# A twelve-stage decoder kernel: an engine for a copy, the place of a product, and the order of the last additions

**Profiler page.** How to read it: one execution, slowest core, us unless ns; L and a number is a source line. 1 busy time by engine, 2 the same in 40 slices (tenths; PEclk the granted TensorE clock), 3 DMA queues, 4 the chain that set the end, 5 groups by cost and what they waited for, 6 DMA issues and landing times.

```text
span 2223.2 us, 34366 instructions
## 1 busy us (share of the span) xinstructions
PE 1971.4 (89%) x11629; PEld 1549.7 (70%) x11629; DVE 1085.4 (49%) x2029; ACT 784.4 (35%) x2868; POOL 458.5 (21%) x502
## 2 busy tenths in 40 slices
PE   7999988987979968997999889999879966888997
PEld 6999975545655544665888878889769953555674
DVE  4444545764236755644555544444331135665443
ACT  2222225764136742223555422222223322653221
POOL 0111132132011101111343301111012210111772
PEclk9999998997989988998999999999879986888999
DMA  9000000000020001103000030000045544000333
GB/s 305 1 0 0 0 21 24 1 1 1 0 97 1 1 1 43 40 2 152 1 0 0 0 152 1 0 0 1 22 159 173 187 145 129 1 1 24 98 102 114
DMA packets 38327, 111.39 MB, mean 50 GB/s; under 512 B 7214, under 2 KB 20726, under 8 KB 32118
## 3 DMA queue, kind: packets, MB, share of 16 engines
q1 hardware_dynamic: 31494, 91.54, 12.0%
q0 software_dynamic: 6720, 18.36, 2.6%
HBM read 97.56 MB, written 12.32 MB: 49 GB/s over the span
## 4 chain that ended last, share of the span: by engine, by line
PE 79%; DVE 10%; issue 5%; ACT 4%; POOL 1%; DMA 1%; DVEq 0%; SPq 0%; POOLq 0%; ACTq 0%
PE bank L420 12%; PE bank L477 8%; PE bank L429 5%; PE bank L1430 5%; PE bank L466 4%; PE bank L1583 4%; PE bank L442 4%; PE bank L1594 4%; PE bank L692 3%; PE bank L1930 3%; PE bank L1334 2%; PE bank L1409 2%; PE bank L751 2%; ACT work L876 2%; PE bank L381 2%
## 5 line engine op out<-in xcount | busy, mean ns | idle before, releaser
L420 PE MATMUL bank<-work,arena_a 128*128 128x256 f32 x1024 | 234.6, 383 | 2.4 <-issue 1.8
L374 POOL TENSOR_TENSOR work<-work,small 128x512 f32<-128x512 f32 x98 | 101.9, 1040 | 642.2 <-DVE small L368 642.2
L420 PEld LDWEIGHTS bank<-work,arena_a 128*128 128x128 f32 x1024 | 196.4, 192 | 30.3 <-issue 2.2
L876 ACT ACTIVATE work<-bank,small 128x128 f32<-128x128 f32 x512 | 180.1, 382 | 71.1 <-DVE small L703 71.0
L605 ACT ACTIVATE work<-bank 128x512 f32<-128x512 f32 x96 | 57.3, 597 | 397.1 <-PE bank L466 397.1
L362 ACT ACTIVATE work<-bank,small 128x128 f32<-128x128 f32 x392 | 138.8, 366 | 166.3 <-DVE small L355 166.3
L692 PE MATMUL bank<-ident,work 128*128 128x128 f32 x768 | 111.7, 293 | 31.3 <-ACT work L876 11.5
L703 DVE TENSOR_REDUCE small<-bank 128x8 f32<-128x1024 f32 (+1 forms) x96 | 117.3, 1223 | 38.2 <-PE bank L751 22.7
L692 PEld LDWEIGHTS bank<-ident,work 128*128 128x128 f32 x768 | 91.9, 150 | 55.9 <-issue 22.8
L477 PE MATMUL bank<-arena_a,work 128*128 128x256 f32 x512 | 127.4, 393 | 1.4 <-ACT work L605 1.4
L466 PE MATMUL bank<-work 128*128 128x128 f32 x768 | 106.7, 283 | 17.0 <-issue 14.0
(11 more groups left out here) (353 smaller groups left out, 3862.2 us busy)
## 6 DMA issues: line engine op xcount, KB each, us to landing
arena_a<-in_fc SPq DMA_DIRECT2D x23, 1028.0 KB, 5.0
arena_b<-in_fc SPq DMA_DIRECT2D x8, 1024.0 KB, 13.1
arena_a<-pairs SPq DMA_DIRECT2D x24, 256.0 KB, 5.5
arena_a<-in_w13e SPq DMA_DIRECT2D x4, 1408.0 KB
arena_a<-in_codes SPq DMA_DIRECT2D x8, 384.0 KB, 3.2
arena_a<-in_scales SPq DMA_DIRECT2D x8, 384.0 KB, 3.7
arena_b<-in_w2e SPq DMA_DIRECT2D x2, 1408.0 KB
arena_a<-in_wq SPq DMA_DIRECT2D x4, 512.0 KB, 10.9
```

Of the source, the lines that this page charges most:

```text
L374: pool.tensor_tensor(probs, probs, rsum[:, r, 0:nh].unsqueeze(2).to_broadcast([P, nh, w]), ALU.mult).then_inc(probs_ready.sem, 1)
L420: last = pe.matmul(PJ[n][:, j * nt:(j + 1) * nt], w[:, k, h * P:(h + 1) * P], v[:, k, :], start=(k == 0), stop=(k == DC - 1))
L876: last = act.activation(PRP[u % 2][:, j * P:(j + 1) * P], SCP[u % 2][:, j * P:(j + 1) * P], ACT.Exp, bias=nmaxp[u % 2][:, j:j + 1], scale=1.0,
```

**Old kernel.**

| what | value |
|---|---|
| median of three runs | 2223.86 us |
| the profiled execution: its time, its span | 2225.05 us, 2223.2 us |
| mean granted TensorE clock of the span | 0.929 |
| busy: TensorE, VectorE, ScalarE, GpSimd | 89%, 49%, 35%, 21% |
| chain that ended last: TensorE, VectorE, ScalarE | 79%, 10%, 4% |
| stage 6, 1110 to 1160 us: TensorE busy, clock | 47.26 of 50 us, 1.00 |
| stage 10, 1890 to 2010 us: TensorE busy, clock | 97.45 of 120 us, 0.84 |
| end, 2180 to 2223 us: TensorE busy, VectorE busy | 30.53 and 17.55 of 43 us |

**Reference program.**

```python
# stage 6: 16 query heads of 128, 4 key/value heads, rotary positions, causal
q = q * cos + _rotate_half(q) * sin
k = k * cos + _rotate_half(k) * sin
scores = jnp.einsum('bhqd,bhkd->bhqk', q, k) / jnp.sqrt(jnp.asarray(HD, dt))
probs = jax.nn.softmax(scores + bias, axis=-1)
out = jnp.einsum('bhqk,bhkd->bhqd', probs, v)
...
# stage 10: attention over channels, 8 heads
qk = jnp.einsum('bdm,bdn->bmn', qh, kh) * scale
sm = jax.nn.softmax(qk, axis=-1)
ret = jnp.einsum('bmn,bcn->bcm', sm, vh)
...
# stage 11: 16 experts, 4 per token, and a shared expert
shared = _silu_and_mul(x @ shared_gate_up_w.T) @ shared_down_w.T
shared = shared * jax.nn.sigmoid(x @ sgate_w.T)
acc = acc + (h @ w2_e.T).astype(jnp.float32) * coef[:, None]
out = shared + sparse_out.astype(x.dtype)
```

**Change tried.** In stage 6 (rotary positions) the product for the values of a later unit is issued ahead of the mix and no longer behind it. In stage 10 VectorE copies all transposed probabilities, and ScalarE none. In stage 11 VectorE adds all four quarters of the routed rows first and the shared expert's second half last; the stores of the last two quarters are released together after it.

```diff
@@ pe_attn128, step
                 if projects:
                     if c.rope:
                         project(b + 1, u + c.lead, far, 1)
-                    else:
-                        values(u + c.lead, far)
+                    values(u + c.lead, far)
                 pe.wait_ge(proj_done.sem, proj_done.at(u * 3 + 3))
...
                 mm.then_inc(mix_ready.sem, 1)
-                if projects and c.rope:
-                    values(u + c.lead, far)
                 if scored:
                     scores(u + c.near, near)
@@ dve_chan
             for u in range(NU):
                 b, p = divmod(u, 4)
-                if p < 3:
-                    dve_copy_transposed(u, PTC)
+                dve_copy_transposed(u, PTC)
@@ act_chan
-            def copy_transposed(u):
-                act.wait_ge(probsT_ready.sem, probsT_ready.at(u + 1))
-                act.activation(PTC[u % 4], TPP, ACT.Copy).then_inc(probsT_done.sem, 1)
-
...
                 exps(u)
-                if u % 4 == 0 and u:
-                    copy_transposed(u - 1)
...
-            copy_transposed(NU - 1)
@@ dve_stage11
             for q in range(4):
-                if q == 2:
-                    dve_shared(1)
                 dve.wait_ge(back_loaded11[q], 64)
...
-                dve.sem_inc(piece_done, 1)
+                if q < 2:
+                    dve.sem_inc(piece_done, 1)
+            dve_shared(1)
+            dve.sem_inc(piece_done, 2)
```

**Outcome.** The edit saved 1.6% of the run time.

The kernel takes 2189.73 us after the change (median of four runs, 2188.76 to 2190.93) and took 2223.85 us before it: a ratio of 0.9844, 95% interval 0.983 to 0.9859.

What follows compares the result with a forecast made beforehand. TensorE was taken to bound stages 6 and 10, the VectorE tail stage 11. The sum was 2223.9 - 12 (stage 6) - 6.7 (stage 11) + 0.3, about 2205.5 us, range 2198 to 2214 us.

Steps and rivals of the forecast that it cites:

- GpSimd's padded keys hold the next scores: Stage 10: VectorE's maximum comes about 0.2 us later, delaying the padded keys that release the next scores at 1943.58.
- stage 10 at about zero: Stage 10, eight batches: some 0.2 us lost per batch at full clock, up to 1 us won at half; about zero.
- minus 3 to plus 2 us for eight batches: Stage 10: range of the copy's move to VectorE over eight batches, counting full and halved clock; about zero.
- Its one warning of a changed clock: Stage 6: a denser TensorE granted only 0.84 would need 45 us more, ending near 2250 us; slower overall given 0.03.
- the value product moved into the wait for VectorE's copy: Stage 6: the 0.45 us product fills TensorE's 0.38 us gap before the mix; 29 units, about 12 us, at most 13.
- the term for the last additions: Stage 11: the last 16 additions, 7.41 us, fit ahead of the shared half; gain about 6.7 us.
- the second store: End of stage 11: both stores follow the shared half, and the second should cost some 0.7 us.

**Why the forecast of 2205.5 us was wrong, and where it held.**

**The main cause.** Stage 10 became 16.0 us shorter, 130.3 to 114.3 us, where about nothing was forecast; the time lies 15.8 us below the forecast. The copy of the fourth unit, 1.03 us, had its place in ScalarE's stream between two units' exponentials, and TensorE waited 1.88 us for it at each turn between two batches. On VectorE it runs while TensorE makes scores and ScalarE exponentials: the wait is 0.88 us and a batch at full clock takes 12.32 us in place of 13.30 us. And the shorter wait keeps the clock: before, the granted clock was 0.78 over the last third of the stage, with batches of 16.4 and 16.5 us; after, 1.00. A kernel with the copy left on ScalarE and TensorE's wait filled with ten useless transpositions separates the two: clock 1.00, batches still 13.3 us, stage 10 in 120.8 us. So in the traced executions some 9.5 us (130.3 - 120.8) belong to the clock and 6.5 us (120.8 - 114.3) to the shorter batches. The clock's part is not the same in every run: the kernel before took 2217.48 to 2233.91 us over eleven runs on one chip. With stage 10's part of the change alone the stage took 114.5 us; with the whole change but that part the kernel took 2204.92 us on that chip, against 2229.09 us before the change and 2193.09 us with the wait filled.

A granted clock of 1.00 here is 2.4 GHz, and transpositions in the slow stretches took about twice as long (1.94 us against 1.06 us): 1.2 GHz, the other level. The Trainium skill, page "TensorE: Matmul & The Clock Gate", section "What's actually happening", says of TensorE that "the default state is throttled, and activity releases the throttle"; the kernel with the filled wait agrees, 1.31 us of work per turn and a clock of 1.00. The same page's "HAM oscillation — how this bites in real kernels" tells of a loop whose wait at every tile drops the clock; this stage agrees in kind, 0.78 before and 1.00 after, though before the change the clock fell only behind some of its turns.

**The step that failed: that GpSimd's padded keys hold the next scores.** The forecast put stage 10 at about zero. It saw that the transposition at the turn would come 1.05 us earlier, and gave this away again because, in the trace before, GpSimd's padding of the keys (end 1943.52 us) came just before the scores (1943.58 us) and so was taken to release them; VectorE's later maximum would then delay everything by 0.2 us per batch. In the trace after, those scores start at 1912.31 us and the padding behind which they were thought to stand at 1912.68 us. In the code the scores of a batch's third unit need the second half of their own batch's keys, which was padded at 1934.81 us; the padding at 1942.91 us was for the batch after. The nearness was chance, and the scores simply follow the transposition on TensorE. VectorE's maximum did come later, by 0.07 us and not 0.2 us: it starts 2.24 us after the batch's last transposition (1908.28 to 1910.52 us), and started 2.17 us after it before (1938.57 to 1940.74 us). The exponentials that need it stood behind ScalarE's copy before, 3.74 us after that transposition; now they follow the maximum, 3.49 us after it, and lost nothing.

**The step that was left out: a clock that answers to the wait.** The forecast took the fall of the clock in stage 10 as given, and counted only what the change does at either level (minus 3 to plus 2 us for eight batches). Its one warning of a changed clock ran the other way, a denser stage 6 granted 0.84 and an end near 2250 us. Stage 6 was granted 1.00 from 1110 to 1160 us with TensorE busy 49.96 of 50 us.

**Stage 6: right in mechanism, a little small.** About 12 us, at most 13, were forecast for the value product moved into the wait for VectorE's copy. The stage gained 13.8 us; a steady unit went from 7.46 to 7.02 us, and 27 of them together gained 11.6 us. The two units ahead of these, part of which ran at half clock (1041.6 to 1061.2 us before, granted 0.83; 1039.0 to 1056.0 us after, granted 0.90), gained 2.5 us, which was not in the forecast, and the last unit gave 0.3 us back. In the kernel with stage 10's part alone the stage took 266.6 us, in the three other kernels of the experiments, which all have the moved product, 252.7 or 252.8 us.

**Stage 11: the term for the last additions was too large.** 6.7 us were forecast for adding all routed rows ahead of the shared half. The additions do fit ahead of the shared half, and from that half's start to the end the time fell by 5.3 us, 11.84 to 6.52 us. The missing 1.4 us are not the second store: the stores end at 2186.5 us, and the program ends 1.7 us later behind GpSimd's drain of 9.73 us, which begins at 2178.2 us with its last multiplication (2178.25 to 2179.51 us). The forecast had no term for it. In the trace before the drain ended at 2217.7 us, far ahead of the last store, and the program ended 0.4 us after the stores. All six traces show this drain at 9,726 or 9,727 ns; in the four with the new order of additions the program ends 0.2 us behind it. The fit, too, was closer than forecast: ahead of the shared half 24 additions took 14.01 us, 0.58 us each, and not the 0.46 us (7.41 us for 16) that they took alone at the end before. Besides, the stage reached its shared half 2.5 us later (205.8 us after the stage's first norm operation, 203.3 us before): its first 22 us were granted a clock of 0.61, against 0.72. The kernel with stage 10's part alone shows the same, 0.57, and the three kernels of the experiments with the copy on ScalarE 0.72 and a stage 11 of 209.7 or 209.8 us. A stage 10 at full clock is not enough to explain it: the kernel with the filled wait had that until its last 6 us (0.87), and still entered stage 11 at 0.72. The cause is open.

**Luck.** Leaving aside that slower entry, the forecasts for stage 6 and for the end of stage 11 came near together, 18.7 us forecast and 19.1 us (13.8 + 5.3) measured, because one was 1.8 us too small and the other 1.4 us too large.

**What to carry to other kernels.**

A releaser in the trace is inferred from what came last; before a gain is given away to it, count in the code which instance the waiting instruction needs. Where TensorE waits regularly and the granted clock in that stage is below 1.00, a shorter wait may be worth more than its length: compare the same batch at both clocks (13.3 and 16.5 us here). When the end of a kernel is shortened, look at which engine's own end comes next; here it was GpSimd's drain, and whether an earlier last multiplication on GpSimd would end the program earlier was not tried.

**What was not expected of the hardware.**

- GpSimd's last drain took 9.73 us in every trace; it begins with its last multiplication, 1.26 us long, and in the trace after it lasts 8.4 us beyond that. The Trainium skill, page "VectorE: DVE Perf Modes", section "The DRAIN you can't avoid", puts the drains around a kernel at some 12 ns on all engines; VectorE's and SyncE's agree (17 and 13 ns), GpSimd's does not, and the measurement decides.
- Useless transpositions made the kernel faster: 2193.09 us with them and 2204.92 us without, on the same chip, with the same copy on ScalarE.
- Waits of 1.88 us, one in each batch of 13.3 us, were followed by half clock at some turns and not at others (kernel before the change); waits of 0.88 us and 0.64 us never were in the steady batches.
